# Four chained blocks over 32 batches on one core: where two foldings of gate columns and one projection of own keys stand in the order of the first steps

## What was changed

The function `fold_next` is cut in two, `fold_gate` being the part behind `free`. The folding of bank "h" in step 0 moves to the end of step -1, behind `scores(7)`, and there waits for `kf` (the bank's last reader) instead of calling `free`. In step 0 `own_keys` moves from behind `scores(1)` to ahead of it, and the folding of bank "ad" from behind `scores(3)` to behind `scores(1)`. Steps 1 and on keep their order, and so do all other engines and queues.

```diff
                     j = 4 * t + FOLD.index(name)
                     free(name)
+                    fold_gate(name, j)
+
+                def fold_gate(name, j):
+
                     pe.wait_ge(ld_ln[j % NLN], 16 * (j // NLN + 1))
...
                     scores(7)
+                    pe.wait_ge(sem("kf"), done(t + 2))
+                    fold_gate(FOLD[0], 0)
                     return
...
                 scores(0)
                 if on["E"]:
                     weighted(1, t - 1, odd)
+                first = isinstance(t, int) and t == 0
+                if first:
+                    own_keys()
                 scores(1)
-                if on["B"]:
+                if first:
+                    fold_next("ad")
+                elif on["B"]:
                     own_keys()
-                if folding(t):
+                if folding(t) and not first:
                     fold_next("h")
...
                     last.then_inc(sem("ad_pe"), 1)
-                if folding(t):
+                if folding(t) and not first:
                     fold_next("ad")
                 if on["A"]:
                     keys_()
```

## What the kernel has to compute

```python
# 0: attention, 16 heads of 16; x is "seq1" (others), side is "seq2" (own)
q = (side + b_self) @ Wq + bq
k_prev = (x + b_prev) @ Wk + bk          # 256 other keys a query
k_self = (side + b_self) @ Wk + bk       # one own key a query
score = concat(q @ k_prev.T * SCALE (masked by length), (q * k_self).sum(-1) * SCALE)
x = x + (softmax(score) @ concat(v_prev, v_self)) @ Wo + bo
# 1: adapter chosen by language, with a layer norm
x = x + layernorm(x + relu(x @ W1[l] + b1[l]) @ W2[l] + b2[l]) * gamma[l] + beta[l]
# 2: linear layer chosen by subject (8 of them)
x = x + x @ weight[s].T + bias[s]
# 3: gated pooling with one of three masks
gate = tanh(x @ W1 + b1) @ v
x = x + (softmax(masked gate) @ x) / count
```

## Where the time went without the edit

| | |
|---|---|
| median of 3 runs | 956.67 us (956.51, 956.67, 958.47) |
| profiled execution: its own time | 958.23 us |
| its span, first to last instruction | 956.0 us |
| mean granted clock of TensorE, of full speed | 0.977 |
| TensorE busy | 914.9 us, 96% of the span |
| VectorE, ScalarE, GpSimd busy | 692.4, 642.9, 604.5 us |

### One profiled run, no edit

The page is one execution under the profiler, slowest core; times in us unless marked ns, Lnnn a source line. Parts: engine busy times, 40 slices in busy tenths (PEclk is TensorE's granted clock), DMA queues, the critical chain, the costliest instruction groups (busy, mean ns, idle before and its releaser), DMA issues. The chain is left out here.

```text
span 956.0 us, 27862 instructions
## 1 busy us (share of the span) xinstructions
PE 914.9 (96%) x8552; PEld 764.4 (80%) x8552; DVE 692.4 (72%) x1609; ACT 642.9 (67%) x1381; POOL 604.5 (63%) x770
## 2 busy tenths in 40 slices
PE   8899999999999999999999999999999999999855
PEld 7787788888888888888888888888888888887544
DVE  7665777777777778777777787777777777776442
ACT  4355777777667777776677777767777776676541
POOL 4234676767666777666667776666767676654551
PEclk9799999999999999999999999999999999999976
DMA  7444434445443444444344444444354454332311
GB/s 241 132 138 142 138 103 141 139 138 158 141 133 109 129 145 137 146 156 134 116 129 133 142 140 146 151 123 131 107 155 130 141 157 143 118 106 70 99 43 34
DMA packets 113193, 124.55 MB, mean 130 GB/s; under 512 B 23525, under 2 KB 95094, under 8 KB 113142
## 3 DMA queue, kind: packets, MB, share of 16 engines
q1 hardware_dynamic: 111368, 121.22, 40.5%
q10 hardware_dynamic: 1774, 2.68, 0.9%
HBM read 63.99 MB, written 8.96 MB: 76 GB/s over the span
## 5 line engine op out<-in xcount | busy, mean ns | idle before, releaser
L1159 DVE TENSOR_REDUCE mx<-SN 128x2 f32<-128x512 f32 x504 | 324.1, 685 | 76.4 <-PE SN L520 76.4
L903 ACT ACTIVATE pt<-ST 128x512 f32<-128x512 f32 x512 | 277.9, 599 | 83.0 <-PE ST L516 81.2
L516 PE MATMUL ST<-qst,kst 64*128 64x256 f32 x1024 | 188.8, 306 | 12.1 <-DVE mx L1159 6.4
L516 PEld LDWEIGHTS ST<-qst,kst 64*128 64x128 f32 x1024 | 137.0, 187 | 67.9 <-issue 28.3
L520 PE MATMUL SN<-kst,qst 63*128 63x256 f32 x1008 | 185.2, 306 | 0.8 <-issue 0.8
L520 PEld LDWEIGHTS SN<-kst,qst 63*128 63x128 f32 x1008 | 133.9, 187 | 1.3 <-issue 0.9
L495 PE MATMUL PV<-pt,vaug 128*32 128x256 f32 x2048 | 124.9, 385 | 0.0
L761 POOL TENSOR_TENSOR ss<-xsin,ss 128x512 fp32r<-128x512 f32 x32 | 40.9, 1278 | 121.7 <-ACT ss L880 114.0
L495 PEld LDWEIGHTS PV<-pt,vaug 128*32 128x32 f32 x2048 | 60.4, 110 | 43.4 <-issue 6.6
L418 PE MATMUL M<-lwp,x2T 128*128 128x320 f32 x384 | 70.8, 321 | 1.0 <-DVE ob L1342 1.0
L761 POOL TENSOR_TENSOR x2T<-x2f,x2T 128x512 fp32r<-128x512 f32 x32 | 41.1, 1283 | 46.5 <-ACT x2T L880 46.5
(11 more groups left out here) (144 smaller groups left out, 2057.2 us busy)
## 6 DMA issues: line engine op xcount, KB each, us to landing
qst<-qp SPq DMA_DIRECT2D x186, 128.0 KB
kst<-kp SPq DMA_DIRECT2D x186, 128.0 KB
xsin<-in_xsT SPq DMA_DIRECT2D x31, 512.0 KB, 3.4
adw<-in_wad SPq DMA_DIRECT2D x32, 322.5 KB, 4.1
pm<-in_pmask SPq DMA_DIRECT2D x32, 257.0 KB, 2.7
xr<-in_x SPq DMA_DIRECT2D x32, 256.0 KB, 4.3
lwf<-in_lwT SPq DMA_DIRECT2D x32, 256.0 KB, 3.1
out<-ob SPq DMA_DIRECT2D x32, 256.0 KB, 2.2
```

The costliest lines, as they stand in the source:

```text
L516: keys = nc.tensor.matmul(ST[e][:, half * S:half * S + S], kst[par][lo_:lo_ + MROW + 1, pair, half * P:half * P + P], qst[par][lo_:lo_ + M ...
L903: nc.scalar.activation(pt[:, g, :, j, :], ST[s % 2][:].rearrange("p (h q) -> p h q", h=2), ACT.Exp, scale=SCALE).then_inc(sem("exp_done"), 1)
L1159: nc.vector.tensor_reduce(out=mx[odd][:, :, 8 * (s // 8) + PH * (1 - s % 2) + s // 2 % PH], in_=(ST if isinstance(t, int) and t == -1 and ...
```

## Timing with the edit

The kernel now needs 0.56% less time.

The change takes 951.34 us (median of 5 runs, 950.35 to 952.26) against 956.67 for before (5 runs, 955.5 to 958.47): 5.3 us less, ratio 0.9944 with a 95% interval of 0.9930 to 0.9959. Timed a second time it took 950.16 us (7 runs) against 955.66 (12 runs), ratio 0.9941 (0.9920 to 0.9963). The profiled execution took 950.35 us, its span 948.2.

The account below looks back on a forecast made before the run. TensorE was taken to pace the middle, its start losing time to two waits and the lower clock behind them. Group 4 moving from 44.38 to 38.46 gave 5.9 us; 951.6 us is the middle of 950.8 and 952.3, range 949.8 to 953.

Parts of the forecast that it names:

- two readings: Cheaper executions of before owe their time to a shorter low-clock stretch (952.3 us) or to something else (950.8 us).
- The folding "h" costs nothing in the first wait: Ahead of group 0 of step 0: folding runs from 27.92 to 28.9-29.0 us, inside the wait ending at 29.38.
- The own keys fit into the second wait: Ahead of group 1 of step 0: own keys run 30.06 to 31.65 us, covered by the 1.64 us wait for VectorE.
- Group 2, 3 and 4: Score groups of step 0 start at 33.78, 36.19 and 38.46 us, where before had 37.37, 41.20 and 44.38.
- The clock stays at the upper level: TensorE's granted clock stays 1.00 from 28 to 60 us, with gaps of only 0.1 to 0.4 us left.
- The clock fell at 30.8 and came back at 40.9: Reading of before's profile: behind the two waits TensorE's granted clock is 0.50, own keys taking 2.93 us against 1.69.
- The middle carries the gain to the end: From 100 to 800 us TensorE is busy 695.92 of 700 us, so whatever starts earlier ends earlier by as much.
- 5.9 us against the profiled execution, 4.3 to 5.9 against the median: Gain from group 4 starting earlier: 958.23 becomes 952.3 us; the median run comes to 952.3 or 950.8 us.
- The first rival: Beginning of step 0: clock falls as before, only the waits are filled; 2.1 us earlier, 954.6 us; chance 0.13.
- second and third rivals: Second: a chain TensorE does not pace takes the gain back, 956.7 us, 0.05. Third: clock stays down, slower, 0.04.

Follow-up runs that it names:

- the five profiles: The kernel before, unchanged, profiled five times: 958.23, 955.5, 952.94, 957.77 and 953.94 us; group 4 15.00, 12.47, 12.57, 14.97 and 13.34 us behind group 0.
- second profile of the change: The change, unchanged, profiled again: execution 950.69 us, group 4 of step 0 8.93 us behind group 0.
- both versions with filled last steps: The change plus thrown-away TensorE products ahead of known waits in steps 31 to 34: 2 to 14 a group, 943.92 us; 2 to 26, 940.96 us.
- second profile of before: The kernel before, unchanged, profiled again: execution 955.5 us, group 4 12.47 us behind group 0, clock low for 3.4 us.
- foldings in both waits: The kernel before plus thrown-away copies of folding "h" ahead of groups 0 and 1 of step 0, nothing moved: 954.15 us, ratio 0.9994.
- fifth profile of before: The kernel before, unchanged, profiled a fifth time: execution 953.94 us, group 4 13.34 us behind group 0, clock low for 6.8 us.
- first profile of before: The kernel before, unchanged, as profiled for the prediction: execution 958.23 us, group 4 15.00 us behind group 0, clock low for 10.2 us.

## Review

### Why the prediction was right

The time, 951.6 forecast and 951.34 measured, and its reason hold: the waits are filled, the clock stays up, and the middle carries the gain. That the time was met to 0.3 us is in part luck: 951.6 was the middle between two readings that nothing told apart then, and by the mean of the five profiles (4.7 us) it would have been 952.0. By its steps:

- *The folding "h" costs nothing in the first wait.* Right: group 0 waits 0.43 us behind it, 0.4 to 0.5 were left by the sum, and four of them cost 2.2 us. In the second profile of the change group 0 waits 0.53 us, and a DMA into qst ends that wait in place of VectorE, 0.1 us later; the prediction had not counted on a DMA there.
- *The own keys fit into the second wait.* Right: 1.70 us from 29.58, and group 1 follows at 31.29 as its maxima allow; TensorE shows no idle time there.
- *Group 2, 3 and 4 at 4.40, 6.81 and 9.08 us behind group 0.* Measured 4.36, 6.68 and 8.99. Group 3 is not VectorE's to hold up, as was thought, but starts when the queries end, since VectorE's rows overlap by 0.1 us each; 0.1 us too much in the sum.
- *The clock stays at the upper level.* Right in both profiles of the change and, in these first steps, in both versions with filled last steps. The rule of the Trainium skill that stood against it (TensorE: Matmul & The Clock Gate, "A second HAM failure mode: psum-queue depth-cycling") does not decide here: between the last group of step -1 and group 4 gaps of 0.43 and 0.21 us remain, and the clock is 1.00. The two longer waits of before, 1.47 and 1.64 us, did bring it down.
- *The clock fell at 30.8 and came back at 40.9.* The prediction's own 0.84 gives 30.7, so the low stretch is 10.2 us; its sums hardly change by it. Its replay also leaves four short gaps ahead of groups 0 to 3 where it counts three.
- *The middle carries the gain to the end.* Right: from group 4 to the weighted sum at 845.51 the change takes 807.61 us. The second profile of before, whose row for the same work follows, takes 848.71 - 41.12 = 807.59; all five lie within 807.4 to 807.8.

```profile
848.71 1.93 PE L495 MATMUL PV<-pt,vaug 128*32 128x256 f32 x32
```

- *5.9 us against the profiled execution, 4.3 to 5.9 against the median.* The first is 6.01 in the two profiles. For the second the reading that other executions have a shorter low stretch is shown by the later profiles (gains of 3.5, 3.6, 4.4 and 6.0 us against the change's 8.96), and the mean over all five profiles, 4.7, lies in the range. The medians differ by 5.3 and 5.5, and 4.7 lies in both intervals (3.9 to 6.7 and 3.5 to 7.6). A part may lie in the last 100 us, where the clock also falls at differing moments: 956.0 - 948.2 = 7.8 us between the first two spans is 6.0 here, 0.5 ahead of group 0 and 1.3 there. But from group 4 to the end the five profiles of before take between 909.4 and 912.2 us and the two of the change 910.3 and 910.5, so no effect of the change on that part is shown.

The first rival (the clock falls all the same) did not come about in the change. Its doubt, that a folding alone has not been seen to hold the clock, stays open: with the folding alone the clock fell, but there the second wait was open; with foldings in both waits the profile shows it held, but the runs show no gain. For the change it did not matter, since the own keys stand in the other wait. Its price of 2.1 us, the new order at the lower clock, was not tried. The second and third rivals are out by the middle and by the clock.

### What to carry to other kernels

A short wait of TensorE is priced twice: its own length, and half-speed work behind it if the granted clock falls, here 2.7 us on average for two waits of 1.5 and 1.6 us. Look for the clock in the windows just behind a wait, and over several profiles, since the length of the low stretch varies; then move work into the wait that is ready by then, or, where none is, products into a bank that nobody reads. In this kernel the end of the pipeline, where TensorE waits most, had more to give than the change itself: 9.2 us.

### What the runs showed of the hardware that had not been expected

- The granted clock can fall after the wait is over and TensorE is at work again: at 32.1 us in the run with only the folding moved, 0.9 us behind the start of group 1 (31.16). In the fifth profile of before it fell at 29.7, as the second wait began.
- The lower level can last through long unbroken work: in the first profile of before TensorE worked without a break from 31.76 and the upper level came back at 40.9, 9.2 us later; in the second it worked from 31.03 and the upper level came back at 34.9, 3.8 us later.
- With the same order and the same waits to 0.01 us, the lower level lasted 3.4, 6.8 or 10.2 us from one execution to the next, and the same work took between 12.47 and 15.00 us, so that by this alone executions of one kernel differ by 2.5 us.
- Thrown-away products made the program faster by 1.0% (950.16 to 940.96) with no work moved.
